# DVE transposes of units 8 to 19 and mixed-column duos in a DLRM interaction tower

## What was changed

Units 4 to 7 are still transposed by TensorE. Units 8 to 19 are transposed by DVE, in one instruction per unit that turns each 32x32 block in place (`fold_unit`), and ACT puts the blocks where they belong with sixteen copies of 32x(4x32). This is asked for 6 duos earlier than the transpose was (4 duos from unit 14 on), and the gathers with it. The pairs inside the units of each group of four and between its units 0 and 1 and its units 2 and 3, which took a "pair", a "pair" and a "four" (for units 16 to 19 a "pair", a "pair" and two "own"), are now in three duos "mix0" to "mix2" of two ordinary matmuls and one full multiply; for two of them ACT builds the factor in `x_mix` with eight copies of 64x512 per group. There are 195 duos where there were 196; the last round has three duos, sits behind the last quads, and round 39 is now one of quads. The one-hot operands have 16 buffers and not 8.

```diff
-GATHER_LEAD = 8
-
-
-GATHERED_FIRST = 3
+GATHER_LEAD = 6
+FOLDED = 8
+GATHERED_FIRST = 20
...
-HOT_SLOTS = 8
+HOT_SLOTS = 16
...
         for u in range(PAIRED):
-            pairs += [("pair", k, u) for k in range(u)]
+            pairs += [("pair", k, u) for k in range(u - u % 2)]
             if u % 4 == 3:
-                pairs.append(("four", u - 3, u))
+                pairs += self.mixed(u)
         full = len(pairs) // ROUND
         self.rounds = [pairs[i * ROUND:(i + 1) * ROUND] for i in range(full)]
         self.quad_start = []
@@ -77,17 +79,16 @@
         for c in range(QUADS):
             u = PAIRED + 2 * c
             self.quad_start.append(len(self.rounds))
-            inside.append(("pair", u, u + 1))
-            if c == QUADS - 1:
-                inside += [("own", u - 2, u - 1), ("own", u, u + 1)]
-            elif u % 4 == 2 and u + 2 < UNITS:
-                inside.append(("four", u - 2, u + 1))
+            if u % 4 == 2:
+                inside += self.mixed(u + 1)
             if len(inside) == ROUND:
                 self.rounds.append(inside)
                 inside = []
             for k in range(0, u, 2):
                 self.rounds.append([("low", k, c), ("low", k + 1, c), ("high", k, c), ("high", k + 1, c)])
-        assert not inside
+        if inside:
+            self.rounds.append(inside)
+        assert all(len(r) == ROUND for r in self.rounds[:-1])
...
+    def mixed(self, u):
+        return [(f"mix{n}", u - 3, u) for n in range(3)]
...
+    def turned_at(self, u):
+        if u < FOLDED:
+            return self.transposed_at(u)
+        return self.transposed_at(u) - (4 if u >= PAIRED else 6)
...
+    def mixture(self, kind, k):
+        m = k + 2
+        return {
+            "mix0": ((k, ((k + 1, 0), (k + 1, 1))), (m, ((m + 1, 0), (m + 1, 1)))),
+            "mix1": ((m, ((m, 1), (m + 1, 1))), (k, ((k, 0), (k + 1, 0)))),
+            "mix2": ((m + 1, ((m, 0), (m + 1, 1))), (k + 1, ((k, 1), (k + 1, 0)))),
+        }[kind]
...
+        x_mix = sb("x_mix", [ROWS, 4, BATCH])
+        x_fold = sb("x_fold", [ROWS, 2, CHUNKS, 2 * DIM])
...
+        hot = [prod[:, n, :, :] for n in range(HOT_SLOTS // 2)]
+        hot += [x[:, u:u + 2, :] for u in range(HOT_UNITS, HOT_UNITS + HOT_SLOTS, 2)]
...
-                    act.wait_ge(unit_transposed, u - HOT_UNITS + 1)
-                nc.scalar.copy(x[:, u, :], hot_ps[u] if u < HOT_UNITS else t_ps[:, :]).then_inc(x_ready, 1)
+                    act.wait_ge(unit_folded, u - FOLDED + 1)
+                    for e in range(ROWS // QUAD):
+                        for b in range(ROWS // QUAD):
+                            to = x[e * QUAD:(e + 1) * QUAD, u, :].rearrange("e (c b) -> e c b", c=CHUNKS)
+                            last = nc.scalar.copy(to[:, :, b * QUAD:(b + 1) * QUAD],
+                                                  x_fold[b * QUAD:(b + 1) * QUAD, u % 2, :, e * QUAD:(e + 1) * QUAD])
+                    last.then_inc(x_ready, 1)
...
+            def save_mixture(k):
+                if k:
+                    before = next(d for d, duo in enumerate(plan.duos) if duo[0] == "mix2" and duo[1] == k - 4)
+                    act.wait_ge(prod_ready, before + 1)
+                act.wait_ge(x_ready, k + 4)
+                for n, kind in enumerate(("mix1", "mix2")):
+                    for half, (_, columns) in enumerate(plan.mixture(kind, k)):
+                        for side, (unit, field) in enumerate(columns):
+                            copied = nc.scalar.copy(x_mix[side * DIM:(side + 1) * DIM, 2 * n + half, :],
+                                                    x[field * DIM:(field + 1) * DIM, unit, :])
+                copied.then_inc(mix_ready, 1)
...
-                        if plan.transposed_at(u) == d:
+                        if plan.turned_at(u) == d:
                             save_x(u)
+                            if u % 4 == 3:
+                                save_mixture(u - 3)
...
+            def fold_unit(u):
+                turn = (u - HOT_UNITS) // GATHER_SLOTS + 1
+                dve.wait_ge(unit_gathered[u % GATHER_SLOTS], 16 * 2 * CHUNKS * turn)
+                dve.wait_ge(x_ready, u - 1)
+                nc.vector.transpose(x_fold[:, u % 2, :, :], gathered[:, u % GATHER_SLOTS, :, :]).then_inc(unit_folded, 1)
             have = {"x": 0, "quads": 0}
             for d, (kind, k, c) in enumerate(plan.duos):
                 r = d // ROUND
+                for u in range(FOLDED, UNITS):
+                    if plan.turned_at(u) == d:
+                        fold_unit(u)
...
-                    if kind == "own":
-                        factor = x[:, k:k + 2, :]
-                    elif kind == "pair":
+                    if kind == "pair":
                         factor = x[:, c:c + 1, :].broadcast_to([ROWS, 2, BATCH])
+                    elif kind == "mix0":
+                        factor = x[:, k + 1:k + 4:2, :]
+                    else:
+                        dve.wait_ge(mix_ready, k // 4 + 1)
+                        n = 0 if kind == "mix1" else 2
+                        factor = x_mix[:, n:n + 2, :]
                 dve.wait_ge(y_ready, d + 1)
                 if d % ROUND == 0 and r >= PROD_ROUNDS:
                     dve.wait_ge(summed, r - PROD_ROUNDS + 1)
-                if kind == "four":
-                    nc.vector.tensor_tensor(prod[0:DIM, d % PROD_SLOTS, :, :], y_ps[0:DIM, d % DUO_SLOTS, :, :],
-                                            x[0:DIM, k + 1:k + 4:2, :], ALU.mult)
-                    nc.vector.tensor_tensor(prod[DIM:ROWS, d % PROD_SLOTS, :, :], y_ps[DIM:ROWS, d % DUO_SLOTS, :, :],
-                                            x[DIM:ROWS, k:k + 3:2, :], ALU.mult).then_inc(prod_ready, 1)
-                    continue
...
+                units = [row for row, _ in plan.mixture(kind, k)] if kind.startswith("mix") else [k, k]
+                need = max(units) + 1
                 if d == 1:
                     need = max(need, HOT_UNITS - 1)
@@ -468,22 +531,10 @@
                 if d >= DUO_SLOTS:
                     pe.wait_ge(prod_ready, d - DUO_SLOTS + 1)
-                if kind == "four":
-                    for half in range(2):
-                        for side in range(2):
-
-                            rows = slice((1 - side) * DIM, (2 - side) * DIM)
-                            last = nc.tensor.matmul(
-                                y_ps[side * DIM:(side + 1) * DIM, d % DUO_SLOTS, half, :],
-                                w[rows, r % W_SLOTS, d % ROUND, half * DIM:(half + 1) * DIM],
-                                x[rows, k + 2 * half + 1 - side, :], start=True, stop=True)
-                    last.then_inc(y_ready, 1)
-                    return
                 for half in range(2):
                     rows = slice(half * DIM, half * DIM + DIM)
-                    u = k + half if kind == "own" else k
                     last = nc.tensor.matmul(y_ps[:, d % DUO_SLOTS, half, :], w[rows, r % W_SLOTS, d % ROUND, :],
-                                            x[rows, u, :], start=True, stop=True)
+                                            x[rows, units[half], :], start=True, stop=True)
...
+                    duos = range(ROUND * r, ROUND * r + len(plan.rounds[r]))
+                    pe.wait_ge(prod_ready, duos[-1] + 1)
...
+                        if u < FOLDED and plan.transposed_at(u) == d:
```

More of the change, by code:

```diff
@@ L108, in gather_times @@
         parts = 2 * CHUNKS
[L109 to L119, removed]
-        return after
+        after = [0] * GATHERED_FIRST
+        at, g = 0, GATHERED_FIRST
+        while g < parts * (UNITS - HOT_UNITS):
+            steps = [((max(0, self.turned_at(u) - GATHER_LEAD) - at) / (parts * (u + 1 - HOT_UNITS) - g), u)
+                     for u in range(HOT_UNITS + g // parts, UNITS)]
+            step, u = min(steps)
+            for n in range(parts * (u + 1 - HOT_UNITS) - g):
+                after.append(1 + int(at + step * n))
+            at, g = max(0, self.turned_at(u) - GATHER_LEAD), parts * (u + 1 - HOT_UNITS)
+        return after
+    def mixed(self, u):
+        return [(f"mix{n}", u - 3, u) for n in range(3)]
     def is_quad(self, r):
@@ L137, in transposed_at @@
         return next(d for d, duo in enumerate(self.duos) if u in duo[1:])
+    def turned_at(self, u):
+        if u < FOLDED:
+            return self.transposed_at(u)
+        return self.transposed_at(u) - (4 if u >= PAIRED else 6)
     def tile_pairs(self, d, half):
         kind, k, c = self.duos[d]
-        if kind == "own":
-            a, b = fields_of(c if half else k)
-            return ((b, a, slice(0, DIM)), None) if half else (None, (a, b, slice(0, DIM)))
-        if kind == "four":
-            upper, lower = fields_of(k + 2 * half), fields_of(k + 2 * half + 1)
-            return (lower[1], lower[0], slice(0, DIM)), (upper[0], upper[1], slice(0, DIM))
+        if kind.startswith("mix"):
```

(45 more changed lines are left out.)

## The program it belongs to

```python
e = jnp.stack([tbl_0[ids[:, 0]], ..., tbl_39[ids[:, 39]]], axis=1)      # 512 x 40 x 64
i_idx, j_idx = np.triu_indices(40, k=1)
viW = jnp.einsum('bpd,pde->bpe', e[:, i_idx, :], W)                     # W: 780 x 64 x 64
z = jnp.einsum('bpe,bpe->bp', viW, e[:, j_idx, :])                      # 512 x 780
h = jnp.concatenate([z, dense_ctx], axis=1)
h = jnp.maximum(h @ W_top1 + b_top1, 0.0)
h = jnp.maximum(h @ W_top2 + b_top2, 0.0)
y = h @ W_top3
```

## Where the time went without the edit

| | us |
|---|---|
| median of 3 runs | 340.69 (340.56 to 340.81) |
| the profiled execution's own time | 342.06 |
| its span | 340.0 |
| PE busy | 330.4 (97%) |
| DVE busy | 254.7 (75%) |
| POOL busy | 210.1 (62%) |
| ACT busy | 36.4 (11%) |
| chain that ended last | PE 87%, POOL 8%, DVE 2% |

### Its profile

One profiled execution on the slowest core, in us unless ns is written; L12 is line 12 of the kernel. 1 busy time (PEld: TensorE's weight loads), 2 busy tenths in 40 slices (PEclk: granted clock), 3 DMA queues, 4 the chain that ended last, 5 costly groups with the idle time before them and its releaser, 6 DMA issues.

```text
span 340.0 us, 4156 instructions
## 1 busy us (share of the span) xinstructions
PE 330.4 (97%) x1708; PEld 116.3 (34%) x1708; DVE 254.7 (75%) x232; ACT 36.4 (11%) x59; POOL 210.1 (62%) x168
## 2 busy tenths in 40 slices
PE   1999999999999999999999999999999999999997
PEld 0333333333333333333323333333343333323442
DVE  3985597887878878786788897888979989990000
ACT  0200010000000000101600005200061000001022
POOL 3788776564656547463232877788897699993000
DMA  6991223232226523222122212122212100000000
GB/s 187 357 286 23 53 62 84 51 75 55 56 79 228 187 52 85 48 55 79 40 54 64 69 47 77 42 74 73 52 58 62 31 2 0 0 2 1 14 0 0
DMA packets 14451, 24.34 MB, mean 72 GB/s; under 512 B 3553, under 2 KB 4449, under 8 KB 14306
## 3 DMA queue, kind: packets, MB, share of 16 engines
q1 hardware_dynamic: 7842, 15.08, 15.1%
q0 software_dynamic: 4096, 4.20, 6.0%
q10 hardware_dynamic: 2496, 4.81, 4.2%
HBM read 23.95 MB, written 0.00 MB: 70 GB/s over the span
## 4 chain that ended last, share of the span: by engine, by line
PE 87%; POOL 8%; DVE 2%; DMA 1%; issue 0%; ACT 0%; ACTq 0%
PE y_ps L485 44%; PE z_ps L506 20%; POOL prod L311 8%; PE y_ps L436 7%; PE y_ps L516 5%; PE t_ps L450 3%; PE y_ps L476 2%; PE y_ps L555 2%; PE t_ps L436 2%; PE t_ps L516 2%; DVE prod L421 1%; DMA lane_rows_sb<-lane_rows 1%; PE y_ps L561 1%; DVE prod L418 0%; DVE prod L416 0%; DVE prod L392 0%
## 5 line engine op out<-in xcount | busy, mean ns | idle before, releaser
L295 POOL DMA_INDIRECT gathered<-in_tbl,ids_sb x128 | 125.9, 983 | 92.7 <-DVE prod L421 60.9
L485 PE MATMUL y_ps<-x,w 64*128 64x512 f32 x768 | 181.0, 606 | 0.3
L421 DVE TENSOR_TENSOR prod<-y_ps,x 128x1024 f32<-128x1024 f32 x96 | 111.4, 1218 | 29.9 <-PE y_ps L485 28.3
L421 DVE TENSOR_TENSOR prod<-y_ps,x_quad 128x1024 f32<-128x1024 f32 x96 | 110.8, 1218 | 10.8 <-PE y_ps L485 9.3
L485 PEld LDWEIGHTS y_ps<-x,w 64*128 64x128 f32 x768 | 68.9, 186 | 102.2 <-issue 75.3
L311 POOL TENSOR_TENSOR prod<-prod 128x1024 f32<-128x1024 f32 x36 | 84.0, 2372 | 6.3 <-DVE prod L421 6.1
L506 PE MATMUL z_ps<-prod,select 128*32 128x512 f32 x640 | 78.8, 600 | 0.2 <-POOL prod L311 0.2
L506 PEld LDWEIGHTS z_ps<-prod,select 128*32 128x32 f32 x640 | 15.8, 108 | 56.1 <-issue 39.8
L436 PE MATMUL y_ps<-prod 128*64 128x512 f32 x96 | 23.0, 644 | 6.8 <-DVE prod L392 6.8
L392 DVE TENSOR_SCALAR prod<-prod,lane_rows_sb 128x1024 f32<-128x1024 int32 x32 | 22.9, 749 | 7.7 <-DMA lane_rows_sb<-lane_rows 5.9
L339 ACT COPY x<-t_ps 128x512 f32<-128x512 f32 x17 | 9.9, 585 | 153.3 <-PE t_ps L450 147.1
(11 more groups left out here) (19 smaller groups left out, 32.1 us busy)
## 6 DMA issues: line engine op xcount, KB each, us to landing
w<-w_rows SPq DMA_DIRECT2D x49, 256.0 KB, 2.8
prod<-hot_ids SPq DMA_DIRECT2D x4, 512.0 KB, 6.2
gathered<-in_tbl,ids_sb POOLq DMA_INDIRECT x128, 2.5
w<-w_rows ACTq DMA_DIRECT2D x1, 1792.0 KB, 8.1
prod<-in_tbl ACTq DMA_DIRECT2D x6, 256.0 KB, 9.3
prod<-in_tbl ACTq DMA_DIRECT2D x4, 128.0 KB, 3.8
w<-w_rows ACTq DMA_DIRECT2D x1, 512.0 KB, 9.6
zT<-dense_rows ACTq DMA_DIRECT2D x4, 32.0 KB, 10.2
```

The lines of the kernel that those rows point to most:

```text
L295: nc.gpsimd.indirect_dma_start(gathered[:, slot, c, s * DIM:(s + 1) * DIM], None, tables[f][:, :], bass.IndirectOffsetOnAxis(ap=ids_sb[:, ...
L421: nc.vector.tensor_tensor(prod[:, d % PROD_SLOTS, :, :], y_ps[:, d % DUO_SLOTS, :, :], factor, ALU.mult).then_inc(prod_ready, 1)
L485: last = nc.tensor.matmul(y_ps[:, d % DUO_SLOTS, half, :], w[rows, r % W_SLOTS, d % ROUND, :], x[rows, u, :], start=True, stop=True)
```

## Forecast, written ahead of the run

TensorE was taken to bound the kernel until 276 us, then POOL's additions. The terms summed as 340.7 - 10.9 (transposes, fours) + 1 (DVE) + 0.5 (ACT waits) - 1 (POOL) = 330.3 us, range 326.5 to 334.5.

## On the chip

New time over old: 0.968, so faster.

The changed kernel took 330.2 us (median of 8 runs, 329.78 to 330.86), the one before 340.78 us beside it. The ratio is 0.968, with a 95% interval of 0.9661 to 0.9699: 3.2% faster. The profiled execution took 330.51 us and has a span of 328.5 us; the profiled execution before took 342.06 us, 1.3 us above its median, with a span of 340.0 us. TensorE's busy time fell from 330.4 to 318.3 us, ACT's rose from 36.4 to 110.8 us, and DVE's hardly moved, from 254.7 to 253.4 us.

What follows compares the result with a forecast made beforehand.

Steps and rivals of the forecast that it cites:

- Transposes: TensorE's chain before 276 us: twelve units' transposes leave it at 0.59 us each, 7.1 us gained.
- Fours to mixed duos: TensorE: a four takes 1.86 us, an ordinary duo 0.91; the first four groups save 0.95 us each, 3.8 us.
- DVE: Twelve transposes at 0.6 us each, 7 us, fit in DVE's slack except at units 16 to 19: 1 us lost.
- ACT: Sixteen small copies, 4 to 5.6 us a unit, plus 2.5 us for quads: just enough time, maybe 0.5 us of waits.
- Last stage: POOL's 18 rounds of additions, now without a break at round 39, may gain 1 us by starting earlier.
- The other two terms there: Last stage: round 39's full sum leaves the path, 0.9 us; the last three duos' sum, two turns, gives 0.9 us back.
- The way to the other side: ACT copies of 0.5 us or more: DVE waits 5 us before each quad stage, ending at 342 us; slower 0.04.

## Afterwards

### Why the prediction was right

**The main cause.** TensorE sets the time until the last stage, and the change takes about 12 us of work off it, of which 10.6 us show in the end. With the transposes of units 8 to 19 put back on TensorE as useless work, and all else of the change kept, the kernel took 338.39 us. The kernel before took 341.62 us beside it, for which the change's ratio of 0.968 gives 330.7 us: 7.7 of these 10.9 us are the twelve transposes. The mixed duos with all transposes on TensorE took 337.14 us against 341.62 us, 4.5 us. The folds without the mixed duos took 334.95 us, 6.7 us. Together that is 11.2 us for 10.9 us, so the parts add up within the noise.

**Transposes: forecast 7.1 us, 8.3 us by the traces.** The forecast took 0.59 us a unit, twelve times. Six units lie inside a round, where the matmuls around them take longer too: 1.92 + 0.58 + 1.92 us, where the matmuls alone take 3.63 us, so 0.79 us each. Six times 0.79 and six times 0.59 us is 8.3 us. The forecast also had the chain run through TensorE without a gap until 276 us; it leaves it for DVE twice, the second time for 2.5 us at 137.35 us, for the two half-height multiplies of a four, and the transpose of unit 12 stands there. So its 0.8 us could be had only since the fours went as well: with the folds alone TensorE got no further ahead of the kernel before at that unit.

The Trainium skill, in "VectorE: DVE Perf Modes", section "The three transpose paths", says that DVE turns only 32x32 blocks and not a full 128x128, and its section "Rules for kernel authors" sends a 128x128 transpose to TensorE when PSUM will do as its destination. By that rule the twelve transposes would have stayed on TensorE; here the measurement decides the other way, since TensorE is the engine that sets the end: a unit costs it 0.59 to 0.79 us, and DVE and ACT, which spend 0.70 and 4.9 us on one, had the time.

**Fours to mixed duos: forecast 3.8 us, 4.3 us by the traces.** A four took 1.86 us and a mixed duo takes 0.91 us. The lead, that is by how much earlier than in the kernel before TensorE starts the sum of a round, shows it: with the mixed duos alone it grew by 1.0 to 1.2 us at each of the four groups of units before the last. The forecast's 0.95 us lacks two things: the three duos beside a four take 2.78 us and not 2.72 us, and behind two of the fours TensorE waited for DVE (47.16 and 137.35 us in the chain before). Record for record a four is no slower: eight in 1.86 us and four in 0.91 us are 0.23 us each. A 64x64 matmul took as long as one with 128 columns, and a four needs four of them for the pairs that a mixed duo has in two. By the code the four matmuls use only two places of the array, each twice; that this is the reason was not tested.

**DVE: forecast 1 us lost in the rounds of units 16 to 19, 0.75 us by the traces.** The fold took 0.70 us, 0.62 us in the chain, beside the estimate of 0.6 us. The lead falls by 0.38 us at round 26 and by 0.37 us at round 34, right behind the fold of unit 16 and of unit 18, and behind no fold before. In the earlier rounds it vanished in DVE's slack, as forecast: with 5.48 us a round for TensorE and 4.63 us for DVE there are 0.85 us.

**ACT: forecast 4 to 5.6 us a unit and 0.5 us of waits, measured 4.9 us and 0.3 us lost.** A copy of 32x128 took 296 ns, sixteen of them 4.9 us. DVE waited 0.9 us, 0.9 us and 0.5 us for ACT before the three stages of quads; of that, TensorE's lead lost 0.3 us, at the last. Before that wait the chain of the changed kernel is ACT's for 15 us without a gap.

The Trainium skill has a table in "VectorE: DVE Perf Modes", in its section "The TRN2 errata — SBUF-src ops pay a fixed extra latency per instruction", that gives ScalarE 224 + N cycles at 1.2 GHz for N elements a partition. An estimate from it is 293 ns for 128 elements and 613 ns for 512; the trace agrees, with 296 and 616 ns. By these two rows the part that doesn't shrink with the elements is an estimated 0.19 us, two thirds of a small copy; so sixteen pieces of a tile take 4.9 us where the one copy of the whole tile out of PSUM took 0.585 us.

**Last stage: forecast 1 us gained by an earlier start of POOL, measured none.** This is the step that failed. POOL has 18 additions in one row, 41.8 us or 2.32 us each, since round 39 no longer gives it a break; TensorE waited 1.22 us for the last of them, and the lead went from 12.50 us at the sum of round 45 to 12.36 us at round 47. The two rows, from the timeline of the changed kernel:

```profile
250.59 41.82 POOL L340 TENSOR_TENSOR prod<-prod 128x1024 f32<-128x1024 f32 x18 [0.38 <-DVE prod L483]
292.46 1.07 PE L557 MATMUL z_ps<-prod,select 128*32 128x512 f32 x8 [1.22 <-POOL prod L340]
```

The other two terms there are right: round 39 gives 0.86 us, and the last sum, two turns in place of one, takes 1.84 us for 1.00 us and gives 0.84 us back.

**The sum.** The terms read from the traces make 8.3 + 4.3 + 0.9 - 0.8 - 0.75 - 0.3 - 0.1 = 11.5 us (in this order the transposes, the fours, round 39, the last sum, the folds, ACT and POOL), the difference of the two spans (340.0 and 328.5 us). The forecast's terms made 10.4 us: the transposes 1.2 us, the fours 0.5 us, folds and ACT 0.4 us too careful, and POOL 1 us too hopeful. By the medians the change gives 10.6 us and not 11.5 us: the profiled execution before took 342.06 us, 1.3 us above its median, the one after 0.3 us. So the forecast total of 330.3 us lay within 0.1 us of the measured 330.2 us in part by luck. Its terms were 1.1 us too careful against the traces, which the difference between profile and median almost cancels, and the phase before the first duo alone moved by 1.4 us among six profiles. Each term lies within 1.2 us of its forecast.

**The way to the other side was real, and priced too low.** The forecast said that small copies of 0.5 us, 8 us a unit, would make DVE wait some 5 us before each of the three stages of quads, and would end at 342 us. Its own terms make more: three times 5 us on 330.3 us is 345 us. With 27 copies a unit in place of 16, 7.1 us a unit for 4.9 us, the kernel took 350.1 us. The waits before the three stages were 5.8, 4.9 and 4.9 us, as forecast, though for copies shorter than its 8 us a unit; units 8 to 13, which it had late too, cost nothing there. The three waits grew by 13.3 us, 4.4 us a stage on average, which is what two units of 2.2 us more each add: ACT has no time to spare before a stage. The other 6 of the 19.4 us were in no term of the forecast. Behind TensorE's idle times of 4.0, 3.6 and 4.5 us its granted clock fell to 0.50; that these 6 us are the clock's is a difference and not a run of its own. Such gaps between bursts of matmuls are what the Trainium skill warns of in "TensorE: Matmul & The Clock Gate", section "Why this matters for your kernels", since the clock goes down behind them; the trace agrees, with 0.50 behind gaps of 3.6 to 4.5 us. In the changed kernel DVE's waits for ACT were under 1 us, and the granted clock was 1.00 in every stretch.

### What to carry to other kernels

Where one engine sets the end, price a piece of work by what it takes from that engine's row, its neighbours' lost overlap included, and not by its total on all engines: 0.7 us on DVE and 4.9 us on ACT replaced 0.6 to 0.8 us on TensorE, and paid. Then look at the deadline of the engine that takes the work over and not at its share of busy time: ACT was 34% busy, and DVE already waited 0.5 to 0.9 us for it before each stage of quads. When the first engine is freed, ask which of the others runs without a gap to the end; here POOL's additions did, and gave back what the freed time promised there.

### What the runs showed of the hardware

- Four transposes of 128x128 float32 take 0.59 us in the chain, and 0.2 us more when they stand inside a round, whose matmuls then take 1.92 + 1.92 us and not 3.63 us.
- With 27 copies a unit, TensorE's idle times of 4.04, 3.63 and 4.49 us each brought on a stretch at a granted clock of 0.50 (1.2 GHz), in the first of which twelve matmul records took 5.49 us where 2.85 us are usual. The changed kernel, whose DVE waited under 1 us in the same places, kept 1.00.
- A float32 matmul of 64x64 took as long as one of 64 rows and 128 columns: eight records in 1.86 us, four in 0.91 us.
- Copies of 32x128 float32 on ACT started 0.31 us apart, but 0.20 us apart where the second read the same block as the first and wrote another tile.
- DVE turned 128x512 float32 in 32x32 blocks in 0.70 us, while a multiply with twice the elements and a PSUM source took 1.22 us.
